# Moving the first loads, the weight loads, eight norms and one gate of a fused linear-attention and feed-forward kernel on eight cores

## The diff under test

Five things are changed:
- Chunks 0 and 1 are each loaded in two halves of 64 rows, one half by SyncE's queue and one by ScalarE's. The constants (`cst`) move behind chunk 2. Chunks 4 to 7 are all loaded by SyncE, each behind the landing of an earlier chunk.
- The zero products are 30, 6, 6 and 4 in place of 44, 5 and 5.
- GpSimd issues the first weight loads (K0, V0) once chunk 1 has landed, before once chunk 0 had; K2 and V2 come behind the reciprocal root of chunk 6, the later ones behind that of chunk 7, before from that of chunk 3 on. `iota` comes first.
- The norms of chunks 24 to 31 run in own steps 8, 10, ... 22, before in 6, 8, ... 20. GpSimd's reciprocal roots of them follow.
- In own step 9, VectorE runs the gate ahead of `sum_squares(0)`, before behind it.

```diff
@@ x_sem @@
             if c < 8:
-                return d_x[c], 16
-            return d_x[(c - 8) % 3], 16 * ((c - 8) // 3 + 2)
+                return d_x[c], 32 if c < 2 else 16
+            k = (c - 8) % 3
+            return d_x[k], 16 * ((c - 8) // 3 + (3 if k < 2 else 2))
@@ sync_program @@
+            e.dma_start(out=x_tile(0)[0:64], in_=x_pre[0:64, :]
+                        ).then_inc(x_sem(0)[0], 16)
+            e.dma_start(out=ident[:], in_=id_h).then_inc(d_id, 16)
+            e.dma_start(out=x_tile(1)[0:64], in_=x_pre[128:192, :]
+                        ).then_inc(x_sem(1)[0], 16)
+            x_load(2)
             e.dma_start(out=cst[:], in_=cst_h).then_inc(d_cst, 16)
-            x_load(0)
-            e.dma_start(out=ident[:], in_=id_h).then_inc(d_id, 16)
-            x_load(2)
-            e.wait_ge(d_x[0], 16)
-            x_load(4)
-            e.wait_ge(d_x[2], 16)
-            x_load(6)
+            for c in range(4, 8):
+                e.wait_ge(*x_sem((2, 3, 3, 4)[c - 4]))
+                x_load(c)
@@ tensor_program @@
-            zeros(44)
+            zeros(30)
             turn(0)
-            zeros(5)
+            zeros(6)
             turn(1)
-            zeros(5)
+            zeros(6)
             turn(2)
+            zeros(4)
@@ vector_program @@
-                if 6 <= i <= 20 and i % 2 == 0:
-                    stats(21 + i // 2)
+                if 1 <= b <= 2 and m % 2 == 0:
+                    stats(20 + i // 2)
...
-                    sum_squares(g)
-                    gate(done)
+                    if g == 0:
+
+                        gate(done)
+                        sum_squares(g)
+                    else:
+                        sum_squares(g)
+                        gate(done)
@@ scalar_program @@
-            x_load(1)
-            x_load(3)
+            for c in range(2):
+                e.dma_start(out=x_tile(c)[64:128],
+                            in_=x_pre[c * 128 + 64:c * 128 + 128, :]
+                            ).then_inc(x_sem(c)[0], 16)
+            e.dma_start(out=x_tile(3)[:], in_=x_pre[3 * 128:4 * 128, :]
+                        ).then_inc(x_sem(3)[0], 16)
...
-            e.wait_ge(d_x[1], 16)
-            x_load(5)
             normalise(0)
             for c in range(1, 8):
                 normalise(c)
-                if c == 1:
-                    x_load(7)
                 evacuate(c - 1)
...
-                if 6 <= i <= 20 and i % 2 == 0:
-                    normalise(21 + i // 2)
+                if 1 <= b <= 2 and m % 2 == 0:
+                    normalise(20 + i // 2)
@@ gpsimd_program @@
-            e.wait_ge(d_x[0], 16)
+            e.iota(iota[:], pattern=[[1, 1024]], base=0, channel_multiplier=0,
+                   allow_small_or_imprecise_dtypes=True).then_inc(g_init, 1)
+            rsqrt_first(0)
+            e.wait_ge(*x_sem(1))
             weights(WK, Wk_h, 0, d_wk)
             weights(WV, Wv_h, 0, d_wv)
-            rsqrt_first(0)
+            rsqrt_first(1)
             weights(WK, Wk_h, 1, d_wk)
-            rsqrt_first(1)
+            rsqrt_first(2)
             weights(WV, Wv_h, 1, d_wv)
-            rsqrt_first(2)
-            e.iota(iota[:], pattern=[[1, 1024]], base=0, channel_multiplier=0,
-                   allow_small_or_imprecise_dtypes=True).then_inc(g_init, 1)
-            for m in range(2, 7):
-                rsqrt_first(m + 1)
+
+            for c in range(3, 7):
+                rsqrt_first(c)
+            weights(WK, Wk_h, 2, d_wk)
+            weights(WV, Wv_h, 2, d_wv)
+            rsqrt_first(7)
+            for m in range(3, 8):
                 weights(WK, Wk_h, m, d_wk)
                 weights(WV, Wv_h, m, d_wv)
-            weights(WK, Wk_h, 7, d_wk)
-            weights(WV, Wv_h, 7, d_wv)
...
             add_square(5)
-            rsqrt_first(24)
             wf_load(7)
...
-                if g < 7:
-                    rsqrt_first(25 + g)
+                if g < 8:
+                    rsqrt_first(24 + g)
```

More of the change, by code:

```diff
@@ L778, in scalar_program @@
         def scalar_program(e):
-            def x_load(c):
-                e.dma_start(out=x_tile(c)[:], in_=x_pre[c * 128:(c + 1) * 128, :]
-                            ).then_inc(x_sem(c)[0], 16)
             def staging_free(c):
```

## The program it belongs to

```
def _L0_attn_ref(x, Wr, Wk, Wv, Wo, decay, ln_w):          # x: (4, 4096, 1024)
    r = sigmoid(x Wr^T); k = x Wk^T; v = x Wv^T
    dec = sigmoid(decay); scale = exp(t * log(clip(dec, 1e-7)))
    cum = cumsum(k * v / clip(scale, 1e-10), axis=1)
    y = rmsnorm(r * cum * scale, ln_w)
    return y Wo^T

def _L0_ffn_ref(h, W, b, lora_down, lora_up, down_aux, up_aux):
    return h W^T + b + h (up_aux (lora_up (lora_down down_aux)))^T

x = x + _L0_attn_ref(layernorm(x), ...)
x = x + _L0_ffn_ref(layernorm(x), ...)
```

## Where the time went without the edit

| | before |
|---|---|
| time, median of 3 runs (lowest to highest) | 451.21 us (450.45 to 451.42) |
| the profiled execution: its time, its span | 450.32 us, 448.8 us |
| spans of the eight cores | 446.7 to 448.8 us |
| TensorE matmul busy | 433.9 us (97%) |
| VectorE / GpSimd / ScalarE busy | 294.8 (66%) / 210.6 (47%) / 167.5 us (37%) |
| chain that ended last: TensorE / DMA / VectorE | 87% / 5% / 2% |

### Profiler output for the unedited kernel

The page is one execution under the profiler, slowest core; times in us unless marked ns, Lnnn a source line. Parts: engine busy times, 40 slices in busy tenths (PEclk is TensorE's granted clock), DMA queues, the critical chain, the costliest instruction groups (busy, mean ns, idle before and its releaser), DMA issues.

```text
span 448.8 us, 7310 instructions; the slowest of 8 cores (446.7 to 448.8 us)
## 1 busy us (share of the span) xinstructions
PE 433.9 (97%) x2314; PEld 208.2 (46%) x2314; DVE 294.8 (66%) x483; ACT 167.5 (37%) x182; POOL 210.6 (47%) x242
## 2 busy tenths in 40 slices
PE   8889999999999999989999999999999999999996
PEld 3464545444444444434445545455454444445442
DVE  2739565465555789986786766867656566664775
ACT  1885554455444422133523515325132142122330
POOL 1771111165666225494736753565453553655210
PEclk9999999999999999999999999999999999999998
DMA  7999822768794912231142230211214112112004
GB/s 225 231 229 196 208 71 67 155 140 177 173 181 144 276 50 96 79 110 48 47 140 61 81 121 23 93 48 49 100 46 136 47 49 93 48 50 92 29 26 182
DMA packets 15957, 49.58 MB, mean 110 GB/s; under 512 B 2202, under 2 KB 2202, under 8 KB 15920
## 3 DMA queue, kind: packets, MB, share of 16 engines
q1 hardware_dynamic: 9072, 31.51, 22.2%
q0 software_dynamic: 6272, 15.52, 16.7%
q10 hardware_dynamic: 576, 2.10, 1.4%
HBM read 47.32 MB, written 8.39 MB: 124 GB/s over the span
## 4 chain that ended last, share of the span: by engine, by line
PE 87%; DMA 5%; DVE 2%; issue 2%; POOL 1%; ACT 1%; SPq 0%; DVEq 0%; POOLq 0%; ACTq 0%
PE PS L359 56%; PE PS L493 12%; PE PS L513 12%; PE PS L327 3%; DMA XT<-x_pre 2%; DMA XR<-x_pre 2%; PE PS L343 2%; PE PS L457 1%; PE PS L351 1%; PE PS L474 1%; ACT lnc L790 1%; DVE bn L593 0%; POOL SQ L942 0%; DVE bn L594 0%; POOL rs L919 0%
## 5 line engine op out<-in xcount | busy, mean ns | idle before, releaser
L359 PE MATMUL PS<-lnT,WV 128*128 128x512 bf16 x496 | 115.0, 379 | 0.6 <-DVE KP L743 0.6
L359 PE MATMUL PS<-lnT,WK 128*128 128x512 bf16 x496 | 115.1, 379 | 0.5 <-DVE KP L734 0.5
L824 ACT ACTIVATE TH<-PS 128x512 f32<-128x512 f32 x32 | 19.1, 596 | 160.5 <-PE PS L359 160.5
L359 PEld LDWEIGHTS PS<-lnT,WK 128*128 128x128 bf16 x496 | 47.7, 98 | 60.2 <-issue 4.7
L359 PEld LDWEIGHTS PS<-lnT,WV 128*128 128x128 bf16 x496 | 47.9, 98 | 56.0 <-issue 1.1
L359 PE MATMUL PS<-lnT,WR 128*128 128x512 bf16 x256 | 60.5, 379 | 1.8 <-ACT TH L824 1.8
L493 PE MATMUL PS<-WO,yT 128*128 128x512 bf16 x256 | 57.8, 379 | 0.0
L513 PE MATMUL PS<-WF,ln2T 128*128 128x512 bf16 x256 | 57.7, 379 | 0.0
L790 ACT ACTIVATE lnc<-XT,nb,rs 128x1024 bf16<-128x1024 f32 x27 | 33.4, 1238 | 50.5 <-POOL nb L922 50.5
L919 POOL TENSOR_TENSOR rs<-ve,kconst 128x1 f32<-128x1 f32 x32 | 18.4, 574 | 69.2 <-DVE ve L598 69.2
L750 DVE TENSOR_TENSOR_SCAN STA<-dec,carry,KP 128x512 f32<-128x512 f32 x32 | 43.9, 1372 | 5.9 <-DVE KP L743 5.9
(11 more groups left out here) (101 smaller groups left out, 488.6 us busy)
## 6 DMA issues: line engine op xcount, KB each, us to landing
XT<-x_own SPq DMA_DIRECT2D x18, 512.0 KB, 5.9
XR<-x_own SPq DMA_DIRECT2D x14, 512.0 KB, 3.7
out<-X SPq DMA_DIRECT2D x14, 512.0 KB, 2.9
XT<-x_pre SPq DMA_DIRECT2D x10, 512.0 KB, 8.5
X<-WfT POOLq DMA_DIRECT2D x8, 512.0 KB, 4.0
WK<-WkT POOLq DMA_DIRECT2D x8, 256.0 KB, 14.5
WV<-WvT POOLq DMA_DIRECT2D x8, 256.0 KB, 16.6
WR<-WrT POOLq DMA_DIRECT2D x8, 256.0 KB, 5.1
```

The lines of the kernel that those rows point to most:

```text
L359: ins = e.matmul(psum, W[:, m * 1024 + kc * 128: m * 1024 + (kc + 1) * 128], lnT[:, o:o + 512], start=(kc == 0), stop=(kc == 7))
L824: e.activation(out=TH[i % 2][:], in_=bank(0), func=AF.Tanh, scale=0.5).then_inc(a_th, 1)
```

## Timing with the edit

New time over old: 1.0044, so close to no change.

The changed kernel takes 452.98 us (median of 10 runs, 452.42 to 455.70) where the kernel before takes 451.5 us (median of 10 runs). Two of these runs of before, near 480 us, were disturbed and are left out of the ratio; the median of the other eight is 451.3 us. The ratio is 1.0044, with a 95% interval of 1.0028 to 1.0060: slower by 2.0 us (1.3 to 2.7, from the ratio).

The account below looks back on a forecast made before the run. The prediction took TensorE as busy without a gap from 223.5 to 405 us, so earlier savings reach the end whole: 451.2 - 2.0 (start) - 1.8 (own steps) = 447.4 us. It predicted 447.5 us, range 446.2 to 449.6 us.

Parts of the forecast that it names:

- the start: Stretch up to the landing of chunks 6 and 7, which close the stage: 2.0 us gained.
- the own steps: Later steps with the norms of chunks 24 to 31: moving the norm out of step 6 gains 1.8 us.
- should land 1 to 2.5 us sooner: Start: chunks 6 and 7 land this much sooner, with K2 to V3 no longer competing.
- The first product of K: Start, TensorE: comes at about 16 us in place of 18.8 us; worth nothing alone, the stage's end counts.
- Chunk 0 in halves: Start: halves on two queues bring chunk 0 about 3 us earlier than 8.6 us.
- K2: Weight load needed at about 35 us, issued at about 24 us, which should do.
- The prediction's strongest risk: K0 and V0, or K2, land late; TensorE waits 3 us against 1.8 us gained: 452.4 us. Slower got chance 0.04.
- TensorE's wait of 1.82 us for the tanh: R product of step 8 waits for step 7's tanh; with the norm out of step 6 this goes, 1.8 us gained.
- should be done about 0.5 us before its transposes are due: Step 8: chunk 24's norm is ready about 0.5 us before its transposes are due.
- The gate ahead of the first sum: Gate at 207.57 us: gives next to nothing, as the residual waits for GpSimd's root until 208.85 us anyway.
- the saturated stretch: TensorE is busy without a gap from 223.5 to 405 us, so savings ahead of it reach the end whole.

## Looking back

### Why the prediction was wrong

Forecast were 447.5 us (446.2 to 449.6 us) and a chance of 0.88 for faster, as a sum of 2.0 us gained in the start and 1.8 us in the own steps. Measured were 452.98 us, 2.0 us lost by the ratio of 1.0044: 1.3 us gained in the own steps (with these alone changed the kernel had a ratio of 0.9971), and so 3.3 us lost in the start.

**The main cause.** Chunks 4 and 5, and with them 6 and 7, are asked for too late. The kernel before asks for chunk 5 when chunk 1 has landed (5.5 us on its slowest core) and for chunk 4 when chunk 0 has (8.6 us). The changed one waits for chunks 2 and 3 and asks for both only from 12.3 us on. From 10 to 13 us the DMA engines then moved 153 GB/s in place of 311. Chunk 4, asked for 3.7 us later, landed 4.4 us later (21.5 us against 17.1 us). Chunk 6 was asked for at the same time as before (13.2 us against 13.0 us), but chunks 4 and 5 were still to come in the same queue, and it landed at 27.0 us in place of 23.2 us; that the two ahead of it held it up is read from the rows. The prefix steps began 4.0 us later (median of eight cores, 37.3 against 33.3 us). With only the waits of these four loads put back to chunks 0 to 3, all else of the change kept, the kernel took 448.99 us, a ratio of 0.9964 to before in place of 1.0044: 3.6 us, the whole loss of the start. With the late loads alone in the kernel before it became 3.9 us slower. Which of the four waits costs how much was not tried.

**The step that failed** is the sentence that chunks 6 and 7 "should land 1 to 2.5 us sooner, although their loads are now issued behind later chunks"; chunk 6 landed 3.8 us later. It took the DMA engines to be the limit all through the start, so that fewer weights in the way had to bring the chunks sooner. It did not ask what stood in the queues at each moment. The chain of waits of the kernel before begins with two loads in a row, 10.47 us and 10.07 us long; in the changed kernel the second of them is chunk 4's. A load that starts 3.7 us later can win that back only by a shorter duration, and chunk 4's did not shrink (8.5 us before, 9.2 us after). With the weight loads put back to their old places the engines were busy all of 10 to 13 us, and the kernel stayed at 1.0054: bytes moved there that are not the chunks' are worth nothing. The gain of 2.0 us that was put on the rest of the changed start did not show either: with the four loads early again, the halves, the held-back weights and the fewer zeros kept, the ratio of 0.9964 is only 0.0007 (0.3 us, inside the intervals) below that of the own steps alone.

**The first product of K** was forecast for about 16 us and came at 19.0 us on the slowest core, against 18.8 us before. In TensorE's program it stands behind the transposes of chunk 2. Chunk 2 landed only 0.7 us sooner (12.3 against 13.0 us), its transposes began 0.65 us sooner (17.73 against 18.38 us), and the four new products of zeros behind them took that up. So the earlier chunk 0 could not bring it forward. Chunk 0 in halves came 2.6 us sooner, and chunk 1, whose halves now stand behind those of chunk 0 in both queues, 4 us later (9.6 us against 5.5 us). Both were in at 9.6 us in place of 8.6 us. The Trainium skill, "DMA: Bandwidth & Descriptors", section "Rules for kernel authors", states that two transfers to disjoint halves of the partitions run through the same 16 engines, and advises one transfer of 128 partitions. The trace agrees so far as the pair of chunks was in no sooner. That this product's time is worth nothing by itself was argued rightly.

**K2**, the third block of K's weights, was forecast to be issued at 24 us and was at 30.2 us, behind the root of the late chunk 6. No wait of TensorE for it shows. The prediction's strongest risk was that TensorE waits 3 us for late weights, at 452.4 us; that it came near the measured time is luck, for on the changed kernel's slowest core no weight was waited for: the chunks were.

**The clock.** In its wait of 4.71 us for chunk 4 TensorE idled, and from 27 to 30 us the granted clock was 0.50, the lower of its two levels (1.2 GHz), against full in the kernel before; a half product of K took 1.91 us in place of 1.04 us. With 16 products of zeros put into that wait the clock stayed at 0.97 over 18.8 to 34.1 us in place of 0.78, and the time did not fall (453.85 us, ratio 1.0060): on all eight cores TensorE waited for chunk 6's norm instead, 0.19 to 2.30 us. By these rows the slow products lay in time that was lost already. The Trainium skill, "TensorE: Matmul & The Clock Gate", section "HAM oscillation — how this bites in real kernels", counts such throttled time as a cost beside the wait for the data; here the runs show none.

**The own steps** were right in mechanism and too large in size. TensorE's wait of 1.82 us for the tanh went, as forecast, and so did one of 0.46 us for VectorE. The sentence that chunk 24's norm "should be done about 0.5 us before its transposes are due" was wrong: GpSimd takes its root behind the square of the previous step, the gate that feeds this square ran 1.79 us instead of 0.69 us beside GpSimd's work, and the transposes waited 1.12 us. 1.82 + 0.46 - 1.12 = 1.2 us; the kernel before with the own steps changed alone gained 1.3 us. The gate ahead of the first sum moved little, as forecast: GpSimd's root behind the sum, no longer beside a gate, took 0.55 us in place of 0.97 us, and the residual, which still waited for that root (0.88 us), began 1.0 us after the sum in place of 1.5 us. No wait of TensorE hung on it.

**That the saturated stretch passes on** what lies ahead of it was right, in the other direction: TensorE is busy 181.5 of 181.5 us from 223.5 to 405 us in both kernels, and in the chain that ended last of the slowest core a product that began at 227.0 us before began at 231.0 us, one that began at 390.9 us at 394.9 us.

### What to carry to other kernels

Before holding a load back to make room for another, write down for each moment which loads would then be in flight, and count how many stand in a row up to the one that closes the stage, each with the time from issue to landing that the trace gives. A load that is first needed late should wait for the earliest event that keeps enough loads in flight, not for the latest that still looks harmless. An earlier first piece is worth nothing if the last piece of the same stage comes later.

### What the runs showed of the hardware that was not expected

- Two queues were not better than one. With chunks 4 to 7 asked for early, the ratio was 0.9990 with chunks 5 and 7 on ScalarE's queue and 0.9964 with all four on SyncE's. Chunk 6, issued at 12.0 us with two queues and at 11.8 us with one, landed at 23.2 us in the first and at 21.2 us in the second on core 0. ScalarE's first norm also began later, at 10.0 us against 9.2 us in the changed kernel, since it stood behind the wait for chunk 1. Which of the two makes the 1.2 us was not tried. The Trainium skill, "DMA: Bandwidth & Descriptors", section "Issuing engines are not separate DMA queues", states that loads started by several engines run on the same 16 engines and interleave; the runs agree that a second queue brings nothing.
- The kernel before with the late loads alone showed two kinds of core in one execution: chunk 4 landed 5.4 to 6.0 us after its issue on four cores and 8.1 to 8.7 us after it on the other four, and the starts ended at 34.4 to 35.7 us and at 38.4 to 38.8 us. On the slower four chunk 0 had landed later too (10.0 to 10.6 us against 9.0 to 9.2 us). Why was not settled.
- VectorE's gate of 128x512 took 0.68 to 0.69 us in most places and 1.79 us where it began together with GpSimd's multiply of squares (199.28 us in the changed kernel). That the two disturb each other was only read from the rows, not tried.
